# A transformer block on eight cores: the 8-bit rounding all on the vector engine, a merged query-key weight, and a new order of vector steps

## The chip, the cores and the metric

The kernel runs on the 8 cores of one Trainium2 chip. Each core takes one sequence of 256 tokens by 256 features and runs the whole block on it; the weights are the same on each core, and the cores do not talk to each other. The metric is device time in microseconds of the slowest core. The engines of a core are TensorE (PE), VectorE (DVE), ScalarE (ACT), GpSimd (POOL) and SyncE (SP, which only issues loads and stores here).

## The reference

```
x = x + attn_a(layernorm(x))       # ln1, 16 heads of 16 with one shared k and v, causal; wo; ln2, MLP 256-1024-256 with gelu
x = x + ffn(layernorm(x))          # down(silu(gate(x)) * up(x)), inner width 768
x = x + attn_b(layernorm(x))       # one head of width 256, no mask
x = x + ffn(layernorm(x))          # the same ffn weights again

ffn:    wq = w.astype(float8_e4m3fn).astype(float32);  y = (x @ wq) * scale
attn_b: q, k, v = split(x @ w_qkv.T + b_qkv);  softmax(q @ k.T / sqrt(256)) @ v @ w_out.T + b_out
```

## The kernel before

A value in 32 bits is split into a high part, which TensorE takes in one fast pass (type fp32r), and a low part, the rest. A product of two split values is three fast products, hi x hi, hi x lo and lo x hi. ACT makes the high parts by a copy and DVE the low parts by a subtraction. TensorE can also take raw 32-bit tiles, in more passes.

Each engine runs the steps of one hand-written list, ORDER, from first to last, and takes from each step its own part. Steps are named with a half (128 tokens) or a unit: bn, var, ln (statistics, variance, normalised rows hn), tr (transposes of hn), k, q, selk, selq, sm, mt, st, pv, ta, nrm, ts (first attention), wo, fc, proj (MLP), gu, down and gv, dv (the two FFNs), sc and res (scale and residual), kb, qb, vw, sb, pt, out (second attention), and warm.n (matmuls on zeros that keep TensorE busy; WARM gives bank and count). wvo multiplies w_v and w_out ahead of time, so that vw gives values that have w_out in them. BANK gives each step its PSUM banks; `emptied` on PE waits for the last reader of a bank. POOL computes rstd in the var steps by a power, and it is on the way of every layer norm.

Beside the list, weights are prepared at fixed places. DVE_PREP, ACT_PREP and POOL_PREP name, for a step, what the engine does right behind it:

- An 8-bit weight (gate, up, down) is rounded to the grid of float8 in halves 0 and 1 (128 x 768 each), by stages: m takes the exponent (L636), g makes the rounding number (L641), s adds it (L645), b takes it away again, c clamps and writes the fp32r tile (L649). Stages m, g, s, c are DVE's; stage b is POOL's (L424), so that c on DVE waits for POOL. One tile, grid, serves all three weights: m of up waits for b of gate, m of down for b of up (GRID_BEFORE).
- A 32-bit weight is split by ACT, hi (L490) and minus the weight (L493); then a DMA of POOL adds the raw weight to it, which leaves the low part (SHIFTED_LO, L413): wo, wfc, wproj, wvb, wout, wqkb.

POOL also adds residual bases: base[2] in step fc (L454) for res2, wvo_lo and bvo in ln3.1 (L460, L463), base[4] in step qb (L469) for out.

In the second attention kb and qb make k and q (12 products each, three for each 128 by 128 block), ACT and DVE split them with their biases (L525, L713), vw makes the values, sb the scores, DVE the maximum of a row (L812) and its negative (L813), ACT the exponential (L607).

Of the kernel before, what the change touches and what calls it, by code (L numbers as in the profile page):

```python
# [103 lines left out]
CHUNKS = {"gate": 2, "up": 2, "down": 2, "wfc": 4, "wproj": 4, "wqkb": 2}  # L104


def build(nc, x, columns, rows, wq, wkv, wo, wfc, wproj, w_qk_t, w_v, w_out_t, gate_w, up_w, down_w, out):
    ctx = ExitStack()
    with ctx:
# [117 lines left out]
        SPLITS = ("tr1", "ts", "tr2", "tr3", "tr4", "tr5", "qb", "kb", "vw", "pt")  # L227
# [982 lines left out]
```

## Time and profile before

| | us |
|---|---|
| runs shown, median (range) | 106.73 (106.39 to 107.07) |
| profiled execution, its own time | 106.82 |
| its span on the slowest core (core 1) | 105.1 |
| spans of the eight cores | 101.9 to 105.1 |

| engine | busy us | share | instructions |
|---|---|---|---|
| PE | 87.1 | 83% | 553 |
| DVE | 79.9 | 76% | 179 |
| ACT | 62.8 | 60% | 131 |
| POOL | 43.8 | 42% | 59 |

Times in the trace count from the start of the span. The ends of PE's rows are modelled and overlap the next; what counts there is the distance from start to start. A row can merge several instructions, "x3" behind it is their number, and "[1.30 <-PE bank L986]" says that the engine stood idle so long before it and what ended that. Spans on POOL are rough.

### The profile page before, as it was taken

Reading aid. Unit: us, or ns where it says so; the run is one execution under the profiler, and the core shown is the slowest. Engines: PE = TensorE matmul, PEld = TensorE weight load, DVE = VectorE, ACT = ScalarE, POOL = GpSimd, SP = SyncE. Lnnn points to the kernel's source line nnn. Section 1 sums busy time; section 2 is a strip of 40 time slices with the busy share of each in tenths; the row PEclk is TensorE's granted clock in tenths of the full one; section 3 lists DMA queues with packets and bytes.
Section 4 is the critical chain, followed back from the end, with each engine's and each line's share of the span. In section 5 each row is a group of like instructions: output and inputs, shape, how many; then the busy total and the mean of one; then the engine's idle time right before and its main releaser. Section 6 shows DMA issues by size and latency. Waiting matters only on the chain.

```text
span 105.1 us, 1694 instructions; the slowest of 8 cores (101.9 to 105.1 us)
## 1 busy us (share of the span) xinstructions
PE 87.1 (83%) x553; PEld 64.5 (61%) x553; DVE 79.9 (76%) x179; ACT 62.8 (60%) x131; POOL 43.8 (42%) x59
## 2 busy tenths in 40 slices
PE   5951998997895499249999988999969979999970
PEld 2220886664432285028999985997627967479960
DVE  4393888994969959879999995799873676738961
ACT  4307395789989397318799725766413648138700
POOL 6345850345899303990796322680072000400000
PEclk9999999999999859985999999999999999999998
DMA  2889999999700890395047190000000000000002
GB/s 75 115 140 234 299 362 357 297 276 304 257 19 0 176 206 17 75 215 109 0 79 127 22 181 0 6 0 0 0 0 0 0 6 0 3 0 0 6 0 100
DMA packets 6297, 10.67 MB, mean 102 GB/s; under 512 B 784, under 2 KB 4112, under 8 KB 6288
## 3 DMA queue, kind: packets, MB, share of 16 engines
q1 hardware_dynamic: 5136, 7.15, 24.0%
q0 software_dynamic: 1152, 3.41, 16.8%
q8 instruction: 5, 0.08, 0.3%
q14 instruction: 4, 0.03, 0.1%
HBM read 6.88 MB, written 0.26 MB: 68 GB/s over the span
## 4 chain that ended last, share of the span: by engine, by line
PE 35%; DVE 31%; issue 10%; POOL 8%; ACT 7%; DMA 6%; SPq 1%; POOLq 1%; DVEq 0%; ACTq 0%
PE bank L840 22%; DMA wq_raw<-in_wq 6%; DVE hn L692 5%; DVE grid L636 4%; POOL rstd L433 3%; PE bank L893 3%; DVE qst L782 3%; ACT probs L566 3%; POOL gate_raw L424 2%; PE bank L915 2%; DVE wfc_raw L791 2%; POOL probs L476 2%; DVE grid L641 2%; ACT in_full L513 2%; DVE bnst L676 2%
## 5 line engine op out<-in xcount | busy, mean ns | idle before, releaser
L893 PE MATMUL bank<-zeros_b 128*128 128x512 bf16 x67 | 20.4, 443 | 1.1 <-DVE zeros_b L651 1.1
L433 POOL TENSOR_TENSOR rstd<-veps,neg_half 128x1 f32<-128x1 f32 x10 | 6.1, 612 | 26.9 <-DVE veps L687 26.9
L893 PEld LDWEIGHTS bank<-zeros_b 128*128 128x128 bf16 x67 | 7.0, 110 | 8.1 <-issue 3.1
L760 DVE TENSOR_REDUCE m<-bank 128x2 f32<-128x512 f32 (+1 forms) x12 | 7.5, 683 | 0.8 <-PE bank L977 0.7
L791 DVE SCALAR_TENSOR_TENSOR wfc_raw<-bank,columns,wproj_raw 128x256 f32<-128x256 f32 x12 | 5.8, 480 | 2.6 <-ACT wproj_raw L600 2.1
L600 ACT ACTIVATE wproj_raw<-bank,columns 128x256 f32<-128x256 f32 x12 | 5.7, 474 | 3.1 <-PE bank L840 2.8
L534 ACT ACTIVATE in_hi<-bank 128x256 fp32r<-128x256 f32 x6 | 2.3, 384 | 8.1 <-PE bank L915 8.1
L566 ACT ACTIVATE probs<-bank 128x512 f32<-128x512 f32 x12 | 6.5, 600 | 0.5 <-PE bank L1003 0.3
L476 POOL TENSOR_SCALAR_AFFINE_SELECT probs<-probs 128x512 f32<-128x512 f32 x6 | 4.6, 793 | 3.9 <-ACT probs L566 3.9
L796 DVE TENSOR_TENSOR qst<-wfc_raw,mid_hi 128x256 fp32r<-128x256 f32 x12 | 6.0, 499 | 0.3 <-ACT mid_hi L604 0.3
L604 ACT ACTIVATE mid_hi<-wfc_raw 128x256 fp32r<-128x256 f32 x12 | 5.0, 414 | 1.9 <-DVE wfc_raw L791 1.9
L424 POOL TENSOR_TENSOR up_raw<-up_raw,grid 128x768 f32<-128x768 f32 x2 | 4.5, 2266 | 3.1 <-DVE up_raw L645 3.1
L915 PE MATMUL bank<-ident,hn 128*128 128x128 f32 x16 | 3.4, 296 | 2.8 <-DVE hn L692 2.7
L840 PE MATMUL bank<-down_8bit,mid_hi 128*128 128x256 f32 x24 | 5.6, 288 | 0.2 <-ACT mid_hi L604 0.2
L692 DVE TENSOR_SCALAR hn<-wo_raw,mv,rstd 128x256 f32<-128x256 f32 x4 | 4.9, 1235 | 0.9 <-POOL rstd L433 0.9
L840 PE MATMUL bank<-down_8bit,qst 128*128 128x256 f32 x24 | 5.5, 283 | 0.0
L915 PEld LDWEIGHTS bank<-ident,hn 128*128 128x128 f32 x16 | 1.7, 141 | 6.2 <-DVE hn L692 4.1
L1003 PE MATMUL bank<-qst,kst 128*128 128x512 f32 x12 | 4.8, 460 | 0.8 <-DVE qst L740 0.4
L424 POOL TENSOR_TENSOR down_raw<-down_raw,grid 128x768 f32<-128x768 f32 x2 | 4.1, 2042 | 2.9 <-DVE down_raw L645 2.8
L513 ACT ACTIVATE in_full<-bank,columns 128x128 f32<-128x128 f32 x6 | 2.4, 453 | 4.7 <-PE bank L910 3.5
L594 ACT ACT_TABLE_LOAD x4 | 5.1, 1283 | 0.1
L840 PE MATMUL bank<-in_hi,wfc_hi 128*128 128x256 f32 x16 | 4.9, 334 | 0.0
(214 smaller groups left out, 289.4 us busy)
## 6 DMA issues: line engine op xcount, KB each, us to landing
wfc_raw<-in_wfc SPq DMA_DIRECT2D x1, 1024.0 KB, 12.2
wproj_raw<-in_wproj SPq DMA_DIRECT2D x1, 1024.0 KB, 15.7
wfc_lo<-wfc_raw POOLq DMA_DIRECT2D x2, 512.0 KB, 5.0
wproj_lo<-wproj_raw POOLq DMA_DIRECT2D x2, 512.0 KB, 5.5
gate_raw<-in_gate_w SPq DMA_DIRECT2D x1, 768.0 KB, 10.1
up_raw<-in_up_w SPq DMA_DIRECT2D x1, 768.0 KB, 13.0
down_raw<-in_down_w SPq DMA_DIRECT2D x1, 768.0 KB, 18.1
rows<-in_rows SPq DMA_DIRECT2D x1, 512.0 KB, 7.1
```

The costliest lines, as they stand in the source:

```text
L424: pool.tensor_tensor(chunk(raw[name], n), chunk(raw[name], n), grid_chunk(n), ALU.subtract)\
L433: pool.tensor_tensor(rstd[:, i, c:c + 1], veps[:, i, c:c + 1], neg_half[:, :], ALU.pow)\
L476: pool.affine_select(out=blocks(probs[i][:, r, :], 4), in_=blocks(probs[i][:, r, :], 4), compare_op=ALU.is_ge, fill=0.0, base=0, pattern=[ ...
L566: act.activation(probs[i][:, r, :], bank(step, i, r)[:, :], ACT.Exp, scale=HD ** -0.5)\
L600: act.activation(silu[:, S * t:S * t + S], bank(step, i, 2 * t)[:, 0:S], ACT.Silu, scale=col["gate_scale"][:, t:t + 1]).then_inc(silu_ok, 1)
L692: dve.tensor_scalar(hn[:, i, :], src[:, i, :], mv[:, i, 0:1], rstd[:, i, (n == 1):(n == 1) + 1], ALU.subtract, ALU.mult).then_inc(normed[i ...
L760: dve.reduce_max(dst, src, axis=AX_X).then_inc(max_ok[i], 1)
L791: dve.scalar_tensor_tensor(out=full[:, f], in0=bank(step, i, 2 * t + 1)[:, 0:S], scalar=col["up_scale"][:, t:t + 1], in1=silu[:, f], op0=A ...
L796: dve.tensor_tensor(mid_lo[:, t - 1, :], full[:, S * t - S:S * t], mid_hi[:, t - 1, :].bitcast(F32), ALU.subtract).then_inc(fuse_lo, 1)
L840: ins = pe.matmul(o, sta, mov, start=(first and n == 0), stop=(last and n == len(products) - 1))
L893: pe.matmul(bank(step, i)[:, :], zeros_b[:, :], zeros_b[:, :].unsqueeze(1).broadcast_to([P, 4, P]), start=True, stop=True)
L915: ins = pe.transpose(bank(step, i)[:, P * k:P * k + P], src[:, P * k:P * k + P], ident[:, :])
```

## The change

The rounding number is made negative, so that DVE can do stage b itself, and POOL does no stage b any more. up rounds in a second grid (the tile of probs0), so m of up waits for nothing. The order of DVE's stages, and where the list of ORDER places them, changes. The weights wvb, wout and wqkb are no longer split. PE transposes wq and wk of the second attention (step tw), multiplies them raw into one matrix (mqk), and splits that; step g is one projection of the tokens by it, and the scores are g times the tokens themselves. What the biases bring is put in by two columns (shift, cq). wvo is multiplied raw, too, in three parts. DVE does wvo's low part. POOL's base adds wait for the low parts of the transposes (split_lo).

```diff
-ROUNDER = 1.5 * 2.0 ** 20
+MINUS_ROUNDER = -1.5 * 2.0 ** 20
 ORDER (the lines that differ)
-    pv.0 raw.0 pv.1 pv.2 ta.0 raw.1 ta.1 warm.2 nrm.0 nrm.1 ts.0 ts.1 warm.3
-    wo.0 bn2.0 wo.1 var2.0 bn2.1 var2.1 ln2.0 ln2.1 warm.4 tr2.0 warm.5 tr2.1 warm.6
-    fc.0 proj.0 wvo.0.0 res2.0 bn3.0 var3.0 res2.1 bn3.1 ln3.0 var3.1 ln3.1 tr3.0 wvo.0.1 tr3.1 warm.7
-    gu.0 down.0 sc3.0 res3.0 sc3.1 bn4.0 res3.1 var4.0 bn4.1 var4.1 ln4.0 ln4.1 warm.8 tr4.0 warm.9 tr4.1 warm.10
-    kb.0 qb.0 vw.0 vw.1 sb.0 sb.1 pt.0 pt.1 out.0 bn5.0 out.1 ...
+    pv.0 raw.0 pv.1 pv.2 ta.0 raw.1 ta.1 tw.0 warm.2 nrm.0 nrm.1 ts.0 ts.1 warm.3
+    wo.0 bn2.0 wo.1 var2.0 bn2.1 var2.1 ln2.0 ln2.1 mqk.0 warm.4 tr2.0 wvo.0.0 tr2.1 wvo.0.1 warm.5
+    fc.0 proj.0 warm.6 res2.0 bn3.0 var3.0 res2.1 bn3.1 ln3.0 var3.1 ln3.1 tr3.0 wvo.0.2 tr3.1 warm.7
+    gu.0 down.0 sc3.0 res3.0 sc3.1 bn4.0 res3.1 var4.0 bn4.1 var4.1 ln4.0 ln4.1 warm.8 tr4.0 warm.9 tr4.1 cq.0
+    g.0 cq.1 vw.0 sb.0 sb.1 vw.1 warm.10 pt.0 pt.1 out.0 bn5.0 out.1 ...
-WARM = [(0, 10), (2, 4), (0, 3), (0, 3), (0, 9), (5, 1), (0, 4), (0, 3), (7, 11), (5, 1), (0, 3), ...
+WARM = [(0, 10), (2, 4), (5, 3), (0, 3), (0, 3), (0, 1), (0, 5), (0, 3), (7, 11), (5, 1), (6, 1), ...
-ACT_PREP = {..., "ts.1": [wproj0 to wproj3], "tr2.1": ["wvb0", "wout0"], "fc.0": ["wqkb0", "wqkb1"]}
+ACT_PREP = {..., "ts.1": [wproj0 to wproj3]}
-DVE_PREP = {"var1.1": ["wkv"], "q.0": ["gate.m0", "gate.m1", "gate.g0"], "mt.2": ["gate.s0", "gate.g1", "gate.s1"],
-            "raw.0": ["gate.c0", "up.m0", "up.g0"], "nrm.1": ["up.s0"], "ts.1": ["gate.c1"],
-            "tr2.1": ["up.m1", "up.g1", "up.s1", "up.c0", "down.m0", "down.g0", "down.s0"],
-            "fc.0": ["up.c1", "down.m1", "down.g1"], "var3.1": ["down.c0"], "tr3.1": ["down.s1"],
+DVE_PREP = {"var1.1": ["wkv"], "sm.2": ["gate.m0", "gate.m1", "gate.g0"],
+            "mt.2": ["gate.s0", "gate.g1", "gate.b0", "gate.s1"],
+            "raw.0": ["gate.b1", "up.m0"], "nrm.1": ["up.g0", "up.s0"], "ts.1": ["gate.c0", "up.b0", "gate.c1"],
+            "tr2.1": ["up.m1", "up.g1", "up.c0", "up.s1", "down.m0", "up.b1", "down.g0", "down.s0"],
+            "fc.0": ["up.c1", "down.b0", "down.m1", "down.g1"], "ln3.0": ["down.s1"], "tr3.1": ["down.b1", "down.c0"],
             "gu.0.2": ["down.c1"]}
-POOL_PREP = {"var1.1": ["wq0"], "vp.0": ["wo0"], "st.1": ["gate.b0"],
-             "pv.1": ["gate.b1"], "raw.1": ["wfc0", "wfc1"], "var2.1": ["wproj0", "wproj1", "up.b0"],
-             "fc.0": ["up.b1", "wvb0", "wout0", "down.b0", "wqkb0"], "var3.1": ["down.b1"]}
+POOL_PREP = {"var1.1": ["wq0"], "vp.0": ["wo0"], "raw.1": ["wfc0", "wfc1", "wproj0"], "fc.0": ["wproj1"]}
 BANK: tw in (0, 1), mqk in 3, wvo in (4, 4, 2), g in (2, 3), cq.0 and cq.1 in 6
@@ gpsimd, step fc: base[2]
+                    for j in range(HALVES):
+                        pool.wait_ge(*split_lo("tr2", j))
@@ gpsimd, ln3.1: wvo_lo is gone; bvo and base[4] now in step g
+                    for j in range(HALVES):
+                        pool.wait_ge(*split_lo("tr4", j))
@@ scalar
+                if key == ("nrm", 1):
+                    for r in range(2):
+                        act.wait_ge(*done(("tw", 0), r))
+                        act.activation(chunk(wqk, r), bank("tw", 0, r)[:, :], ACT.Copy).then_inc(wqk_ok, 1)
+                if step == "mqk": ...            # copy to mqk hi
+                if step == "wvo" and parts == [1]: ...  # copy to wvo_hi
                 if key == ("tr3", 1):
-                    act.activation(wvo_full, bank("wvo", 0)[:, :], ACT.Copy).then_inc(wvo_full_ok, 1)
+                    act.activation(shift[:, :], bank("wvo", 0, 2)[:, H:H + 2 * KT + 1], ACT.Copy).then_inc(shift_ok, 1)
@@ vector
                 if stage == "s":
-                    dve.tensor_tensor(whole, whole, g, ALU.add).then_inc(summed8[name], 1)
+                    dve.tensor_tensor(whole, whole, g, ALU.subtract).then_inc(summed8[name], 1)
+                if stage == "b":
+                    dve.wait_ge(summed8[name], n + 1)
+                    dve.tensor_tensor(whole, whole, g, ALU.add).then_inc(rounded8[name], 1)
+                    if step == "tr2":            # behind the low parts: mqk lo from its bank, 128x512
+                    if key == ("vw", 1):         # DVE itself copies the high part
+                if step == "wvo" and parts == [1]: ...  # wvo_lo from its bank, 128x512
+                if key == ("gu", 0): ...         # z_parts: two steps of 128x2
+                if step == "cq": ...             # cq from its bank and shift, 128x1
                 if step == "sb":
-                    dve.tensor_scalar(nmb, mb, -(H ** -0.5), None, ALU.mult)
+                    dve.tensor_scalar(mbc, mb, cq, -(H ** -0.5), ALU.add, ALU.mult)
+                    dve.scalar_tensor_tensor(out=nmb, in0=cq, scalar=H ** -0.5, in1=mbc, op0=ALU.mult, op1=ALU.add)
-                if key == ("ln1", 1):
+                if key == ("bn1", 0):
                     select()
@@ tensor
                 wvo, parts 0 and 1: two raw products of 256 columns each (before: 12 split ones, and two raw for bvo)
+                wvo, part 2: two raw products of 256 columns (bvo) and ten of one column (shift)
+                tw: eight transposes of raw wqkb;  mqk: four raw products of 256 columns
-                kb, qb: 12 products each
+                g: 12 products with mqk hi and lo;  cq: four products of two columns for each half
```

## Rows read from the trace of the kernel before

**Rows 1.** The page, part 2: granted TensorE clock in 40 slices, in tenths.
```profile
PEclk9999999999999859985999999999999999999998
```
**Rows 2.** The chain of waits, in order of time: start us, us, what.
```profile
42.41 3.71 DVE hn L692
...
57.40 1.28 DVE qst L782 x2
...
60.16 0.43 DVE gate_raw L777
...
74.30 0.43 DVE base L803
...
79.93 5.87 PE bank L840 x48
...
91.56 0.42 DVE hn L692
...
101.20 0.43 DVE base L803
```
**Rows 3.** The timeline, DVE and POOL, 28 to 63 us: start, us, instruction.
```profile
28.80 4.30 POOL L424 TENSOR_TENSOR gate_raw<-gate_raw,grid 128x768 f32<-128x768 f32 x2
...
31.36 2.16 DVE L649 TENSOR_SCALAR gate_8bit<-gate_raw 128x768 fp32r<-128x768 f32 x1 [1.00 <-POOL gate_raw L424]
...
37.50 0.55 DVE L649 TENSOR_SCALAR gate_8bit<-gate_raw 128x768 fp32r<-128x768 f32 x1
...
43.48 2.43 POOL L424 TENSOR_TENSOR up_raw<-up_raw,grid 128x768 f32<-128x768 f32 x1
...
45.25 2.11 POOL L454 TENSOR_TENSOR base<-base,wo_raw 128x256 f32<-128x256 f32 x2
...
49.46 0.96 DVE L645 TENSOR_TENSOR up_raw<-up_raw,grid 128x768 f32<-128x768 f32 x1
...
62.18 0.40 DVE L692 TENSOR_SCALAR hn<-gate_raw,mv,rstd 128x256 f32<-128x256 f32 x1
```
**Rows 4.** The timeline, ACT and DVE, 24 to 40 us.
```profile
24.11 5.04 ACT L566 ACTIVATE probs<-bank 128x512 f32<-128x512 f32 x9
...
25.73 0.70 DVE L740 TENSOR_SCALAR qst<-bank 32x512 fp32r<-32x512 f32 x1 [1.30 <-PE bank L986]
...
31.05 0.60 ACT L580 ACTIVATE att_raw<-bank 128x512 f32<-128x512 f32 x1 [0.39 <-PE bank L1021]
...
34.15 0.62 ACT L493 ACTIVATE wfc_lo<-wfc_raw 128x512 fp32r<-128x512 f32 x1
...
36.74 0.38 ACT L534 ACTIVATE ao_hi<-bank 128x256 fp32r<-128x256 f32 x1 [0.54 <-PE bank L915]
...
39.30 0.42 DVE L777 TENSOR_TENSOR wo_raw<-bank,base 128x256 f32<-128x256 f32 x1 [1.25 <-PE bank L840]
```
**Rows 5.** The timeline, DVE, POOL and ACT, 47 to 87 us.
```profile
47.60 0.76 DVE L706 TENSOR_TENSOR in_lo<-in_full,in_hi 128x256 fp32r<-128x256 f32 x2
...
63.76 0.41 DVE L692 TENSOR_SCALAR hn<-gate_raw,mv,rstd 128x256 f32<-128x256 f32 x1 [0.44 <-POOL rstd L433]
...
77.92 1.45 POOL L469 TENSOR_TENSOR y<-gate_raw,probs 128x256 f32<-128x256 f32 x2
...
77.98 0.81 DVE L692 TENSOR_SCALAR hn<-gate_raw,mv,rstd 128x256 f32<-128x256 f32 x1 [0.45 <-POOL rstd L433]
...
86.46 0.47 ACT L607 ACTIVATE base<-bank,nmb 128x256 f32<-128x256 f32 x1
```
**Rows 6.** The timeline, PE: transposes behind an idle stretch; raw products of 256 columns.
```profile
35.34 0.44 PE L915 MATMUL bank<-ident,wq_raw 128*128 128x128 f32 x2 [2.33 <-DVE wq_raw L769]
...
62.91 1.03 PE L840 MATMUL bank<-wout_raw,columns 128*128 128x256 f32 x4
```
**Rows 7.** DMA issues: out<-in, queue, count, KB each, us from issue to landing.
```profile
wproj_lo<-wproj_raw POOLq DMA_DIRECT2D x2, 512.0 KB, 5.5
...
wqkb_lo<-wqkb_raw POOLq DMA_DIRECT2D x1, 512.0 KB, 4.6
```

More of the change, by code:

```diff
@@ L185, in build @@
         mid_lo = qst
-        qkb_hi, qkb_lo = (mid_hi[:, 4 * n:4 * n + 4, :] for n in range(2))
-        wvo_hi, wvo_lo, wvo_full, bvo = kst, mid_lo[:, MT_FF:, :], probs[0][:, 0, :], probs[0][:, 1, 0:H]
+        g_hi, g_lo = (mid_hi[:, KT * n:KT * n + KT, :] for n in range(2))
+        wqk = sb("wqk", [P, 2 * KT, H])
+        wvo_hi, wvo_lo = (sb(f"wvo_{part}", [P, KT, H], F32R) for part in ("hi", "lo"))
+        bvo = probs[1][:, 1, 0:H]
+        grids = [grid, probs[0][:, :, :].rearrange("p a n -> p (a n)")]
+        shift = sb("shift", [P, 2 * KT + 1])
+        z_parts = sb("z_parts", [P, KT, 2], F32R)
+        cq = sb("cq", [P, HALVES])
+        mbc = sb("mbc", [P, HALVES])
         vw_hi, vw_lo = w["wo"]
@@ L226, in build @@
         pe_done, hi_made, lo_made = halves("pe_done"), halves("hi_made"), halves("lo_made")
[L227 removed]
+        SPLITS = ("tr1", "ts", "tr2", "tr3", "tr4", "tr5", "g", "vw", "pt")
         AFFINE = ("tr1", "tr2")
@@ L629, in prepare @@
                 name, stage, n = part[:-3], part[-2], int(part[-1])
-                whole, g = chunk(raw[name], n), grid_chunk(n)
+                whole, g = chunk(raw[name], n), grid_chunk(name, n)
                 if stage == "m":
@@ L778, in _ @@
                         .then_inc(cur_ok[n][i], 1)
+                if step == "wvo" and parts == [1]:
+                    dve.wait_ge(wvo_hi_ok, 1)
+                    dve.tensor_tensor(flat(wvo_lo), bank(step, i)[:, :], flat(wvo_hi).bitcast(F32), ALU.subtract)\
+                        .then_inc(wvo_ok, 1)
+                if key == ("gu", 0):
+                    dve.wait_ge(shift_ok, 1)
+                    z = shift[:, KT:2 * KT]
+                    dve.tensor_copy(z_parts[:, :, 0], z).then_inc(z_hi_ok, 1)
+                    dve.wait_ge(z_hi_ok, 1)
+                    dve.tensor_tensor(z_parts[:, :, 1], z, z_parts[:, :, 0].bitcast(F32), ALU.subtract).then_inc(z_ok, 1)
+                if step == "cq":
+                    dve.wait_ge(*done(key))
+                    dve.tensor_scalar(cq[:, i:i + 1], bank(step, i)[:, 0:1], bank(step, i)[:, 1:2],
+                                      shift[:, 2 * KT:], ALU.add, ALU.add).then_inc(cq_ok[i], 1)
                 if step == "fc":
@@ new lines, in _ @@
+                        ins.then_inc(pe_done[0], 1)
+                if step == "tw":
+                    pe.wait_ge(loaded["wqkb"], 16)
+                    for r in range(2):
+                        emptied(step, i, r)
+                        for b in range(2):
+                            c = P * (2 * r + b)
+                            for a in range(KT):
+                                ins = pe.transpose(bank(step, i, r)[:, H * b + P * a:H * b + P * a + P],
+                                                   raw["wqkb"][:, a, c:c + P], ident[:, :])
+                        ins.then_inc(pe_done[0], 1)
@@ L1058, in _ @@
+                if step == "mqk":
+                    emptied(step, i)
+                    pe.wait_ge(wqk_ok, 2)
+                    for t in range(KT):
+                        ins = accumulate([(bank(step, i)[:, H * t:H * t + H], wqk[:, k, P * t:P * t + P],
+                                           wqk[:, KT + k, :]) for k in range(KT)])
+                    ins.then_inc(pe_done[0], 1)
                 if step == "vw":
@@ L1136, in _ @@
                         ins.then_inc(pe_done[j], 1)
-                if step in QKV_AT:
-                    need("wqkb")
+                if step == "g":
+                    pe.wait_ge(mqk_ok, 1)
                     for r in range(KT):
                         emptied(step, i, r)
-                        both([features("wqkb", P * (QKV_AT[step] + r), bank(step, i, r)[:, 0:S])], "tr4", key)
+                        both([features("mqk", P * r, bank(step, i, r)[:, 0:S])], "tr4", key)
+                if step == "cq":
+                    pe.wait_ge(z_ok, 1)
+                    pe.wait_ge(*split_lo("tr4", i))
+                    emptied(step, i)
+                    accumulate([(bank(step, i)[:, 0:2], part[:, k, tokens(i)], z_parts[:, k, :])
+                                for part in (in_hi, in_lo) for k in range(KT)]).then_inc(pe_done[i], 1)
                 if step == "sb":
```

137 lines of the change are left out of this document (79 added, 58 removed).

## The prediction

> **What bounds the kernel now.** I read the page first: no engine is busy for the whole span, so none is the bound by its sum, and the clock row shows two dips, to 0.5 in the slices around 38 and 48 us, where TensorE falls to its lower level (1.2 GHz) after standing idle [rows 1]. Then the chain of waits, to see who holds the end up: its largest single piece that is no matmul is one normalisation, hn of ln2.1, with 3.71 us [rows 2]. The same instruction takes 0.40 us in ln3 [rows 3], so some 3.3 us are a wait inside it. The timeline of POOL shows what runs there meanwhile: the rounding add up.b0, 2.43 us [rows 3]. It is a pattern: a tensor_scalar between two SBUF tiles that meets a POOL tensor_tensor ends about when that one ends. gate.c0 takes 2.16 us beside gate.b1 and gate.c1 0.55 us with POOL quiet [rows 3]; there are three such places in all. POOL's add of a 128x768 chunk costs 2.1 to 2.4 us; the same kind of add on DVE, stage s, costs 0.96 us [rows 3].
>
> **The change part by part.** All times below are on the clock of the profiled execution (span 105.1 us, run 106.82 us, so 1.7 us lie around the span; the median of the runs shown is 106.73 us).
>
> *End of attention, 24 to 40 us.* gate.m0, m1, g0 move from q.0 to behind sm.2, so they stand in front of DVE's negation for mt.2 at 25.73 us, ahead of which DVE stood idle 1.30 us [rows 4]. Three such steps take 1.7 us (0.55 each), and one may meet a POOL mask; the negation starts 0.4 to 0.8 us late, I take 0.6. ScalarE's exponentials run without a gap from 24.11 [rows 4], the last four need that negation, so att_raw of raw.1 moves from 31.05 to 31.65 us. Then come, on ScalarE in order, the six wfc copies (starts 0.52 apart, 31.05 to 34.15 [rows 4]) and, new, the two copies of the transposed weights (same size, 1.04 us) ahead of ts. ts.1's copy thus starts at 36.6, before it was 36.74 [rows 4]: gate.b on POOL no longer delays nrm, but what it frees is used up by ScalarE's queue. Behind ts.1's subtraction DVE now has gate.c0, up.b0, gate.c1 (0.5 + 0.9 + 0.55) instead of gate.c1 alone, so the add of wo.0 stays near 39.4 us, before 39.30 [rows 4]. This stretch gains nothing.
>
> *ln2 to the first MLP product.* up.b0 is gone from POOL and the two base adds wait for tr2's splits, so hn of ln2.1 costs 0.41: it ends at about 43.0 instead of 46.12 us. wproj0's DMA stands ahead of the rstd of var2 on POOL, but its copies are done at 39.1 and the statistics follow wo.0's add at 39.4, so the issue has more than 1 us of its own. PE gets in the way a little: mqk uses wo.0's bank and starts at about 39.8. It is four products of raw 32-bit tiles of 256 columns; the only such row is x4 records in 1.03 us for two products [rows 6], 0.24 us a record, so mqk costs 1.9, the three filler matmuls 0.65, and wvo.0.0 another 0.95 between tr2.0 and tr2.1. tr2.1 then starts at 43.6, 0.5 us after its input. The rest up to the end of in_lo takes 2.1 us as before; in_lo ends at 45.7, before at 48.36 us [rows 5]: gain 2.65 us.
>
> *MLP, where DVE is the queue.* From in_lo to the add of res2.0 (60.16 [rows 2]) DVE took 11.8 us before. After, in order: mqk's low part 0.62; a wait for the base adds on POOL, which now run just here: they take 1.45 us together undisturbed [rows 5] and 2.1 disturbed [rows 3], and the first tensor_scalar arrives 0.6 us after they begin, so 0.5 to 1.5, I take 0.9; eight steps on up and down, five at 0.47 to 0.59 and three at 0.9, 5.25; wvo's low part, 0.62; four mid_lo at 0.64 [rows 2], 2.55; up.c1, down.b0, down.m1, down.g1, 2.5. Sum 12.45 us, res2.0 at 58.15: of 2.65 us gained 2.0 are left. The three new adds here cost DVE about what the waits for POOL cost it. PE follows: fc's 48 products, from 45.3, end at 51; proj needs wvo's low part (same bank 4), at 53.1, and wproj1's DMA, issued behind the base adds at 47.2 to 47.9 and landing 4.6 to 5.5 us later [rows 7], 51.8 to 53.4. From 53.1 its 48 products at 0.118 to 0.122 [rows 2] end at 58.8, before DVE's res2.1 at 59.4. So the DMA costs nothing by the middle value, and 0.3 us of PE slack at the bound.
>
> *ln3.* down.s1 stands between hn of ln3.0 and the statistics of half 1, in place of down.c0 which lay under the wait for rstd: +0.9 us, so hn of ln3.1 comes at 62.65, before 63.76 [rows 5]. PE now runs wvo.0.2 between tr3.0 and tr3.1: 0.95 us as above plus ten products of one column, 20 records. No row shows these; the floor is nothing on the path (hn comes 2.5 us after tr3.0 begins), the ceiling the 0.24 us of a 256-column record, 4.7 us. A record of one column has a weight load and next to no streaming, nearer to a transpose (two in 0.44 us with their latency [rows 6]); I take 0.09 from start to start, 1.8 us, and tr3.1 waits 0.5 us. Gain left 0.6. (The Trainium skill, TensorE: Matmul & The Clock Gate, section LDWEIGHTS, puts a load of 128 columns at 107 ns, an estimate of 2.1 us for the twenty and a sum 0.3 us longer.)
>
> *FFN.* From hn of the second half to the first scaled add takes 63.76 to 74.30 in the first FFN and 91.56 to 101.20 in the second [rows 2, 5]: 10.55 against 9.65, the same work, but the first has three POOL operations beside it (down.b1, wvo_lo, bvo). All leave that stretch. DVE gets down.b1, down.c0 and two tiny steps ahead of it, 0.6 us more than before, which the PE-bound loop can absorb. Gain 0.8 (bounds 0.4 and 0.9), in all 1.4.
>
> *ln4.* The base4 adds move behind tr4's splits; hn of ln4.1 costs 0.81 beside them [rows 5] against 0.40: gain 0.4. In their new place they meet DVE only in operations on PSUM, which show no stretch in the rows.
>
> *Second attention.* 12 + 12 products for k and q become 12 for g, plus two small ones of four records, and vw.1 goes behind sb.1. From the first products (79.93 [rows 2]) to the second exponential (86.46 [rows 5]) it was 6.5 us. After, at 0.118 a product: g 1.4, cq.1 0.2, vw.0 0.7, which makes 2.3; g's low part is ready at 2.5, as ACT and DVE follow the last g product by 0.5 us each; sb.0 ends at 3.1, sb.1 at 3.8; DVE's max of half 1 begins at 4.0 and two tiny steps with their waits follow, for which I allow 0.2 more than before: exponential at 4.9. Gain 1.6. vw.1's copy on DVE, 0.8 us, lies under the exponentials; without that cover it would cost as much.
>
> Sum: 2.65 - 0.65 - 0.9 - 0.5 + 0.8 + 0.4 + 1.6 = 3.4 us; 106.8 - 3.4 = 103.4 us. select moved behind bn1.0 is nothing: it sat, and sits, under a wait for a DMA.
>
> **The rivals.** *(a) DVE loses less:* if the base adds do not hold DVE (-0.9), the one-column products hide (-0.5) and the negation for mt.2 is not late (-0.6), 101.4 us. For it: operations on PSUM are not held. *(b) wproj_lo late:* if POOL cannot write wproj1's descriptors while up.m1, g1, c0 run on DVE (1.6 us), it lands at 53.4 to 55.0 and proj ends up to 1.9 us later, of which 0.6 is slack: 104.7 us, with 52 to 54 us empty on PE. Against it: wqkb's DMA, issued in the midst of such steps, landed in 4.6 us [rows 7]. (This is the rule of the Trainium skill, SBUF — State Buffer, section "SBUF: two separate sides": a DVE operation in a two-port mode locks GpSimd out of writing descriptors. The trace of before does not show it.) *(c) No gain by the adds:* DVE's own adds, six of 0.9 us, cost all that the waits gave, or the one-column products cost 0.24 us a record; then 2.0 to 2.9 us of the sum go: 105.4 to 106.3 us, no change. For it: DVE is the queue in the MLP. *(d) Slower:* TensorE falls to 1.2 GHz in the 2 us that it stands before proj, and the sparse work of ln3 behind it doesn't bring it back. Each product of 256 columns then costs 0.21 instead of 0.12 us: proj's 48 add 4.5 us, less 0.6 of slack, 107.3 us, and the 48 of gu as much again, 111.8; it is slower than before from some 43 such products on, by over 2% from 66 on, and I take 109.5. For it: the clock did fall after an idle stretch of 2.33 us ahead of ts [rows 1, 6]. Against it: it was back within two slices of 2.6 us, and 3 us low cost only 1.35 us, of which 0.6 is slack.
>
> **How the numbers follow.** My sum, 102.3 to 104.6: 0.58; (a) 0.16; (b) 0.10; (c) 0.11; (d) 0.05. A change under 2% (below 104.6 to 108.9 us) is about what a measurement of this kernel cannot tell from none. (a) and nearly all of the sum's case are faster by over 2%, also half of (b): 0.77; same 0.18; slower 0.05. The range 101.5 to 105.4 us takes in (a), the sum, (b) and the near end of (c).
>
> **What would show it.** Right: hn of ln2.1 near 0.4 us; no L424-like POOL add; ts.1's copy on ScalarE near 36.6 and wo.0's add near 39.4; in_lo of tr2 near 45.7; res2.0 near 58; the second exponential 4.9 us after g begins; sc3 10 us or less after hn of ln3.1. Wrong: wo.0's add over 1 us away from 39.4 either way (ScalarE's queue misjudged), proj starting after 54 us, tr3.1 over 1 us behind its hn, a low clock in proj.

## The result and the profile after

The changed kernel took 104.13 us (median of 11 runs, 103.29 to 105.72), the kernel before 107.93 us beside it (10 runs, 106.15 to 110.25). The ratio of the comparable runs is 0.9744, 95% interval 0.9698 to 0.979. On the 106.8 us of the prediction that is 104.1 us (103.6 to 104.6): faster by 2.7 us where 3.4 were forecast. The profiled execution took 105.38 us (span 103.7) and is among the longer ones, because its slowest core, core 2, began late and also lost time to the clock, as follows.

Cores begin at different times (the first exponential of the first attention starts at 19.8 to 22.9 us), so both kernels are compared from that exponential on. All columns are starts in us after it, read from the timelines; the first two are the slowest core of each kernel, the third a core of the same execution of the changed kernel whose clock stayed up.

| mark | before, core 1 | after, core 2 | after, core 1 | predicted gain | gain on core 2 / core 1 |
|---|---|---|---|---|---|
| negation for mt.2 | 3.83 | 4.43 | 4.43 | -0.6 | -0.60 / -0.60 |
| add of wo.0 | 17.40 | 17.21 | 17.22 | 0 | 0.19 / 0.18 |
| end of in_lo, tr2 (input of the MLP split) | 26.46 | 23.21 | 23.23 | 2.65 | 3.25 / 3.23 |
| add of res2.0 | 38.26 | 36.20 | 35.03 | 2.0 | 2.06 / 3.23 |
| hn of ln3.1 | 41.86 | 40.87 | 39.39 | 1.1 | 0.99 / 2.47 |
| first gu product | 43.33 | 43.38 | 41.90 | 0.6 | -0.05 / 1.43 |
| sc3 (end of the first FFN) | 52.40 | 51.57 | 50.11 | 1.4 | 0.83 / 2.29 |
| second exponential of attention b | 64.56 | 62.01 | 60.53 | 3.4 | 2.55 / 4.03 |
| last residual | 80.55 | 78.12 | 76.57 | 3.4 | 2.43 / 3.98 |

Six of the eight cores went as core 2 (last residual at 78.0 to 78.2), two as core 1. Core 2 also began 1.0 us later than core 1 of before (22.91 against 21.90), so of its 2.43 us the span shows 1.4.

The row of wo.0 hides two opposite effects, and so do the 3.98 us. On core 1 of before TensorE's clock fell to its lower level (1.2 GHz) at 36.07 us, behind the 2.33 us that TensorE stood ahead of ts [rows 6], and DVE stood 1.25 us for wo's products [rows 4]. Seven of the eight cores of before had a fall there, 12.9 to 15.1 us after the exponential. Core 7 had none, and its add of wo.0 starts 16.01 us after its exponential (at 20.27) and not 17.40. The timeline of the kernel before, core 7:

```profile
36.28 0.42 DVE L777 TENSOR_TENSOR wo_raw<-bank,base 128x256 f32<-128x256 f32 x1
39.30 0.41 DVE L692 TENSOR_SCALAR hn<-wo_raw,mv,rstd 128x256 f32<-128x256 f32 x1 [0.45 <-POOL rstd L433]
40.39 2.42 POOL L424 TENSOR_TENSOR up_raw<-up_raw,grid 128x768 f32<-128x768 f32 x1
40.74 2.98 DVE L703 CAST in_hi<-in_full 128x256 fp32r<-128x256 f32 x1 [0.19 <-ACT in_full L513]
```

The changed kernel has the eight transposes of tw in that place, and no core of it or of the runs E2 to E12 below fell there. So its own steps delay wo's add by 1.2 us, 0.60 of it through the negation, and the fall that is gone, 1.4 us on core 1, covers it. Core 7 of before ends at 78.95, so against a core without that fall the cores of the changed kernel without one gain 2.4 us and not 4.0. That the transposes are what keeps the clock up there is not shown: no run takes them away alone.

The timeline of the changed kernel, core 2, DVE and POOL, from wo to ln3:

```profile
40.12 0.42 DVE L810 TENSOR_TENSOR wo_raw<-bank,base 128x256 f32<-128x256 f32 x1
43.13 0.41 DVE L718 TENSOR_SCALAR hn<-wo_raw,mv,rstd 128x256 f32<-128x256 f32 x1 [0.45 <-POOL rstd L448]
45.36 0.76 DVE L732 TENSOR_TENSOR in_lo<-in_full,in_hi 128x256 fp32r<-128x256 f32 x2
46.26 1.75 POOL L471 TENSOR_TENSOR base<-base,wo_raw 128x256 f32<-128x256 f32 x2 [3.16 <-DVE in_lo L732]
46.64 0.77 DVE L658 TENSOR_SCALAR probs<-up_raw 128x768 int32<-128x768 int32 x1
47.45 0.98 DVE L663 TENSOR_SCALAR probs<-probs 128x768 f32<-128x768 f32 x1
47.95 1.07 POOL L434 DMA_DIRECT2D wproj_lo<-wproj_raw  x1
52.52 0.68 DVE L815 TENSOR_TENSOR wvo_lo<-bank,wvo_hi 128x512 fp32r<-128x512 f32 x1
53.12 2.49 DVE L832 TENSOR_TENSOR qst<-wfc_raw,mid_hi 128x512 fp32r<-128x512 f32 x4
59.11 0.42 DVE L810 TENSOR_TENSOR gate_raw<-bank,base 128x256 f32<-128x256 f32 x1 [1.10 <-PE bank L894]
63.78 0.41 DVE L718 TENSOR_SCALAR hn<-gate_raw,mv,rstd 128x256 f32<-128x256 f32 x1 [0.66 <-POOL rstd L448]
66.18 0.43 DVE L757 TENSOR_TENSOR in_lo<-bank,in_hi 128x256 fp32r<-128x256 f32 x1 [1.66 <-ACT in_hi L547]
78.15 0.41 DVE L718 TENSOR_SCALAR hn<-gate_raw,mv,rstd 128x256 f32<-128x256 f32 x1 [0.44 <-POOL rstd L448]
```

hn of ln2.1 takes 0.41 us where it took 3.71 [rows 2], hn of ln4.1 0.41 instead of 0.81 [rows 5]. The base adds now hold the two tensor_scalars of up at 46.64 and 47.45, which take 1.75 us together instead of 1.1. DVE's idle time ahead of res2.0, 1.10 us, waits for proj; core 1 has none there. The same stretch on PE, and the second attention:

```profile
53.30 0.36 PE L894 MATMUL bank<-wproj_hi,mid_hi 128*128 128x256 f32 x1 [1.89 <-DMA wproj_lo<-wproj_raw]
53.97 0.28 PE L894 MATMUL bank<-wproj_lo,mid_hi 128*128 128x256 f32 x1
54.87 0.41 PE L894 MATMUL bank<-wproj_hi,mid_hi 128*128 128x256 f32 x1
55.08 0.41 PE L894 MATMUL bank<-wproj_lo,mid_hi 128*128 128x256 f32 x1
62.30 1.03 PE L894 MATMUL bank<-wout_raw,columns 128*128 128x256 f32 x4
63.16 1.84 PE L894 MATMUL bank<-columns,wqk 128*128 128x1 f32 x16
64.86 0.58 PE L894 MATMUL bank<-columns 128*128 128x1 f32 x4
65.31 0.41 PE L969 MATMUL bank<-ident,hn 128*128 128x128 f32 x2
79.62 0.37 PE L894 MATMUL bank<-in_hi,mqk_hi 128*128 128x256 f32 x1
```

From start to start a product of proj takes 0.12 us at 53.9 and 0.21 us from 54.2 on: TensorE is at its lower level (1.2 GHz). The view by windows shows it (columns: window, its length, busy us and count of PE, of its weight loads, of DVE, ACT and POOL, then the granted clock and the DMA):

```profile
54.00:56.00 2.00, 2.00 (x13) 2.00 (x12) 2.00 (x5) 0.46 (x2) 0.00 (x0) 0.54 0.00 0
56.00:58.00 2.00, 2.00 (x13) 2.00 (x13) 1.97 (x4) 0.00 (x0) 0.00 (x0) 0.61 0.00 0
58.00:60.00 2.00, 2.00 (x20) 2.00 (x19) 0.86 (x3) 0.00 (x0) 0.00 (x0) 1.00 0.00 0
```

It costs core 2 1.17 us at res2.0 and 1.55 us at the end against core 1. In the kernel before, each core showed one or two such falls, all at 33 to 50 us, among them those ahead of wo named above; these are gone from the changed kernel.

The first FFN gained 0.88 us (first gu product to sc3: 9.07 before, 8.19 after on core 2). Rows of the kernel before that were not shown, from the timeline of POOL and DVE inside that FFN, say where it was lost:

```profile
68.29 1.48 POOL L460 TENSOR_TENSOR qst<-probs,kst 128x512 fp32r<-128x512 f32 x1
68.94 1.12 DVE L796 TENSOR_TENSOR qst<-wfc_raw,mid_hi 128x256 fp32r<-128x256 f32 x1
69.74 0.92 POOL L463 TENSOR_TENSOR probs<-probs,rows 128x256 f32<-128x256 f32 x1
69.98 1.09 DVE L649 TENSOR_SCALAR down_8bit<-down_raw 128x768 fp32r<-128x768 f32 x1
```

and of the changed kernel the same two DVE operations, with POOL empty:

```profile
69.10 0.42 DVE L846 TENSOR_TENSOR qst<-wfc_raw,mid_hi 128x256 fp32r<-128x256 f32 x1
70.27 0.55 DVE L675 TENSOR_SCALAR down_8bit<-down_raw 128x768 fp32r<-128x768 f32 x1
```

0.70 and 0.54 us are lost beside wvo_lo and bvo on POOL (and 0.30 on a tensor_tensor of the same kind at 67.91, 0.71 us, beside down.b1). From hn of ln3.1 to sc3 the first FFN now takes 10.70 us; less the 1.04 us that tr3.1 waits (E5 below) that is the 9.65 us of the second FFN. Not only a tensor_scalar is held: the first is a tensor_tensor between SBUF tiles.

### The profile page after: what moved, and what is told of

The parts are those of the page before. It is cut to its first block and busy times, and to the rows that moved or that the text cites. A ratio compares the mean times of both kernels' runs of the same rounds, so it can differ in the third digit from the quotient of the medians.

```text
span 103.7 us, 1735 instructions; the slowest of 8 cores (100.3 to 103.7 us)
## 1 busy us (share of the span) xinstructions
PE 89.8 (87%) x574; PEld 68.7 (66%) x574; DVE 77.5 (75%) x192; ACT 58.4 (56%) x123; POOL 26.8 (26%) x49
## 5 line engine op out<-in xcount | busy, mean ns | idle before, releaser
L947 PE MATMUL bank<-zeros_b 128*128 128x512 bf16 x60 | 18.3, 438 | 2.1 <-DVE zeros_b L677 1.1
L947 PEld LDWEIGHTS bank<-zeros_b 128*128 128x128 bf16 x60 | 6.1, 108 | 8.6 <-issue 2.8
L894 PE MATMUL bank<-wproj_hi,mid_hi 128*128 128x256 f32 x16 | 5.1, 336 | 1.9 <-DMA wproj_lo<-wproj_raw 1.9
L846 DVE TENSOR_TENSOR qst<-wfc_raw,mid_hi 128x256 fp32r<-128x256 f32 x12 | 5.0, 417 | 0.3 <-ACT mid_hi L626 0.2
L894 PEld LDWEIGHTS bank<-wproj_hi,mid_hi 128*128 128x128 f32 x16 | 3.9, 241 | 2.1 <-DMA wproj_lo<-wproj_raw 2.1
L894 PE MATMUL bank<-wproj_lo,mid_hi 128*128 128x256 f32 x16 | 5.1, 332 | 0.0
L894 PE MATMUL bank<-in_hi,gate_8bit 128*128 128x256 f32 x24 | 4.9, 286 | 0.0
L894 PE MATMUL bank<-in_hi,up_8bit 128*128 128x256 f32 x24 | 4.8, 282 | 0.0
```

The source lines that it names most:

```text
L846: dve.tensor_tensor(mid_lo[:, t - 1, :], full[:, S * t - S:S * t], mid_hi[:, t - 1, :].bitcast(F32), ALU.subtract).then_inc(fuse_lo, 1)
L894: ins = pe.matmul(o, sta, mov, start=(first and n == 0), stop=(last and n == len(products) - 1))
L947: pe.matmul(bank(step, i)[:, :], zeros_b[:, :], zeros_b[:, :].unsqueeze(1).broadcast_to([P, 4, P]), start=True, stop=True)
```

## The experiments

Marks are again us after the first exponential; "no fall" means a core whose clock stayed at 1.00 up to there.

**Who holds hn: POOL's adds or POOL's other work.** E1 is the kernel before with one rounding add moved out of the way.

```diff
-"var2.1": ["wproj0", "wproj1", "up.b0"], "fc.0": ["up.b1", ...
+"var2.1": ["wproj0", "wproj1"],          "fc.0": ["up.b0", "up.b1", ...
```


> The kernel before, with one edit: POOL does the add up.b0 behind its base adds in step fc, no longer right behind rstd of var2.1 and the two wproj DMAs. Theory (a POOL add between SBUF tiles holds a DVE tensor_scalar that meets it): hn of ln2.1 falls from 3.70 to 0.41 to 1.2 us, unless it now meets a base add; what is left of the stall comes back on later tensor_scalars (up.m1, up.g1, up.c0 wait for POOL), so that the run gains 0 to 1 us. Rival (the issue of the two wproj DMAs on POOL holds hn): hn stays at 1.8 us or more, as long as the two issues take.

Ratio to before 1.0028 (0.9976 to 1.008). hn of ln2.1 fell to 0.41 us on two cores and 0.97 on six, with two wproj issues of POOL beside it, so it was not the DMA issues alone that had held it, but the add behind them. The hold came back one step later. The timeline of E1, core 1:

```profile
41.42 0.97 DVE L692 TENSOR_SCALAR hn<-wo_raw,mv,rstd 128x256 f32<-128x256 f32 x1 [0.45 <-POOL rstd L433]
42.52 2.00 POOL L454 TENSOR_TENSOR base<-base,wo_raw 128x256 f32<-128x256 f32 x2
43.41 3.03 DVE L703 CAST in_hi<-in_full 128x256 fp32r<-128x256 f32 x1 [0.19 <-ACT in_full L513]
43.90 2.39 POOL L424 TENSOR_TENSOR up_raw<-up_raw,grid 128x768 f32<-128x768 f32 x1
```

The cast ends at 46.44, just behind the add's 46.29. The same happened without an edit on core 7 of before, where hn took 0.41 us and the cast 2.98. Moving the add gains nothing; it has to go.

E2 is the changed kernel with stage b back on POOL; the negative rounding number and all else stay.

```diff
-"gate.b0", "gate.b1", "up.b0", "up.b1", "down.b0", "down.b1" in DVE_PREP
+POOL_PREP: "st.1": ["gate.b0"], "pv.1": ["gate.b1"], "var2.1": ["up.b0"],
+           "fc.0": ["wproj1", "up.b1", "down.b0"], "var3.1": ["down.b1"]
```


> The changed kernel, but stage b of the rounding is back on POOL at the places where the kernel before had it (up.b0 right behind rstd of var2.1). Theory: hn of ln2.1, or the conversion behind it, takes about 3 us again; gate.c0 and the first step of down are held for some 1.5 us each; DVE has six adds of 0.9 us less to do. The time is 2 to 3 us above the changed kernel, near that of before. Rival (DVE's own adds cost what the waits for POOL cost, and the gain is the second attention and the first FFN alone): within 0.8 us of the changed kernel.

Ratio 0.9993 (0.9948 to 1.0038): the time is that of before again. The timeline of E2, core 2:

```profile
39.77 2.41 DVE L725 TENSOR_SCALAR hn<-wo_raw,mv,rstd 128x256 f32<-128x256 f32 x2 [0.27 <-POOL rstd L455]
40.10 1.92 POOL L446 TENSOR_TENSOR up_raw<-up_raw,probs 128x768 f32<-128x768 f32 x1
48.04 2.08 POOL L446 TENSOR_TENSOR up_raw<-up_raw,probs 128x768 f32<-128x768 f32 x1 [0.86 <-DVE up_raw L674]
48.46 2.08 DVE L670 TENSOR_SCALAR grid<-grid 128x768 f32<-128x768 f32 x1
51.61 1.83 POOL L446 TENSOR_TENSOR down_raw<-down_raw,grid 128x768 f32<-128x768 f32 x1 [1.49 <-DVE down_raw L674]
52.05 3.75 DVE L839 TENSOR_TENSOR qst<-wfc_raw,mid_hi 128x512 fp32r<-128x512 f32 x4
61.55 1.80 POOL L446 TENSOR_TENSOR down_raw<-down_raw,grid 128x768 f32<-128x768 f32 x1
61.61 1.89 DVE L725 TENSOR_SCALAR hn<-gate_raw,mv,rstd 128x256 f32<-128x256 f32 x1 [0.66 <-POOL rstd L455]
```

The held hn end 0.15 us behind POOL's adds (the first row merges the two halves; the second half takes 1.89 us, with no DMA issue ahead of the add, and not the 3.71 of before). DVE, without its own adds, brings wo's add 0.9 us earlier (16.33), so in_lo is where it was (23.32). E2 loses its time behind that: the grid step takes 2.08 us instead of 0.55, the four mid_lo 3.75 instead of 2.49, hn of ln3.1 1.89 instead of 0.41. proj opens 0.9 us later (31.28 against 30.40), and on cores that had not fallen res2.0 comes 1.25 us and the first gu product 1.70 us later than in the changed kernel (43.60 against 41.90). The other 1.0 of the 2.7 us go with the clock: each core of E2 fell at least once, the slowest one twice in proj and gu. The gains that do not hang on stage b stayed: the FFN took 8.2 us on the two cores without a fall in it (9.7 on the others), and sc3 to the second exponential 10.4 us, as in the changed kernel. E2 runs down.b1 ahead of the FFN, so it does not tell what down.b1 cost there.

E3 lets POOL's base adds go at once, beside hn.

```diff
-                    for j in range(HALVES):
-                        pool.wait_ge(*split_lo("tr2", j))
```


> The changed kernel, but POOL's base adds of step fc do not wait for the low parts of tr2. Theory: the first base add starts beside hn of ln2.1 and holds it for one add, hn 1.1 to 1.9 us in place of 0.41; the two steps behind mqk's low part are no longer held (0.77 and 0.98 fall to 0.55) and wproj1's DMA lands some 2 us earlier, but proj still waits for wvo's low part; in all 0 to 0.8 us slower than the changed kernel. Rival (the place of the base adds is nothing): hn stays at 0.41 and the time is that of the changed kernel.

Ratio 0.9714 (0.9612 to 0.9815). hn costs 0.81 on all cores and in_lo does not move (23.21); proj opens 0.69 us and res2.0 comes 0.69 us earlier (34.34), as the two held tensor_scalars are free again. So, against what was expected, the new waits for split_lo cost more in DVE's queue than they save at hn, by 0.7 us where no clock falls. The 0.4 us more at hn cost nothing, because tr2.1 stands behind mqk and wvo.0.0 on TensorE (in the changed kernel it starts at 44.15, 0.61 us behind hn's end). The timeline of E3, core 2:

```profile
41.05 1.46 POOL L469 TENSOR_TENSOR base<-base,wo_raw 128x256 f32<-128x256 f32 x2
41.11 0.81 DVE L716 TENSOR_SCALAR hn<-wo_raw,mv,rstd 128x256 f32<-128x256 f32 x1 [0.45 <-POOL rstd L448]
```

**The prices of the moves.** E4 puts gate.m0, m1 and g0 back at q.0, ahead of the negation for mt.2.

```diff
-DVE_PREP = {..., "sm.2": ["gate.m0", "gate.m1", "gate.g0"],
+DVE_PREP = {..., "q.0": ["gate.m0", "gate.m1", "gate.g0"],
```


> The changed kernel, but gate.m0, m1 and g0 stand behind q again, as before. Theory (they make DVE's negation for mt.2 late, PE and ACT follow, and ACT's queue carries that to ts): PE no longer stands idle 1.00 us ahead of st.2, ts.1's high part and the add of wo.0 come 0.7 to 1.0 us earlier from the first exponential on, and the run is 0.7 to 1.0 us shorter. Rival (the stretch is bound by the stages behind raw.0 on DVE): wo.0's add does not move, no gain.

Ratio 0.9773 (0.9682 to 0.9865). Every mark from the negation (3.83) to the last residual without a fall (75.95) is 0.60 to 0.62 us earlier. That is the number that the prediction took for the negation's delay. Nothing behind it takes the 0.6 us up again, so by the marks this part of the change is a plain loss (the ratio does not show it).

E5 puts wvo.0.2, with the one-column products, ahead of proj.

```diff
-    fc.0 proj.0 ... tr3.0 wvo.0.2 tr3.1 warm.7
+    fc.0 wvo.0.2 proj.0 ... tr3.0 tr3.1 warm.7
```


> The changed kernel, but PE's wvo.0.2 (two raw products and ten of one column) stands between fc and proj, where PE waits 2.1 us, and no longer between tr3.0 and tr3.1, where it makes tr3.1 1.1 us late. Theory: it takes 3.0 us (0.95 + 20 records at 0.105); proj opens 0.9 us later, gu follows hn of ln3.1 by 1.5 us again instead of 2.5, and PE has no idle stretch there, so proj runs at the upper clock on all cores; the time of the slowest core falls by 0.4 us (no core dips) to 1.9 us. Rival (the clock falls for what comes before, whatever PE does in front of proj): a stretch of products at 0.21 us stays on most cores, gain 0 to 0.4 us.

Median 104.56 us (4 runs, no ratio). From hn of ln3.1 to the first gu product it takes 1.47 us instead of 2.51, so tr3.1's wait behind these products is 1.04 us. But proj opens 0.96 later and the end without a fall, 76.5, is the same: given back. TensorE has no empty place ahead of proj here, and yet three cores fell in proj, which the theory had excluded.

E6 puts vw.1 in front of the scores again.

```diff
-    g.0 cq.1 vw.0 sb.0 sb.1 vw.1 warm.10
+    g.0 cq.1 vw.0 vw.1 sb.0 sb.1 warm.10
```


> The changed kernel, but vw.1 stands ahead of sb.0 again, on PE and DVE. Theory (its place is worth its six products and its two DVE steps): the second exponential comes 0.7 to 0.8 us later behind hn of ln4.1, 7.5 us instead of 6.76, and the time is 0.7 us longer. Rival (the merged weight alone gives the gain of the second attention): no change.

Ratio 0.9761 (0.9676 to 0.9845); from hn of ln4.1 to the second exponential 7.56 us instead of 6.76, 0.8 more, and the end without a fall 77.30 instead of 76.57.

**What opens proj.** The profile names the DMA of wproj_lo for PE's 1.89 us. By the trace that DMA landed 4.63 us behind its issue, at 52.6, and wvo's low part on DVE ended at 53.20, 0.1 us before proj. E7 issues it in var2.1; E8 also puts DVE's work on up and down behind wvo's low part.

```diff
-POOL_PREP = {..., "fc.0": ["wproj1"]}
+POOL_PREP = {..., "var2.1": ["wproj1"]}
E8 also:
-            "tr2.1": ["up.m1", "up.g1", ...
+            "warm.5": ["up.m1", "up.g1", ...
```


> The changed kernel, but POOL issues wproj1's DMA right behind rstd of var2.1 instead of behind the base adds, so beside hn of ln2.1. Theory (wvo's low part on DVE and the DMA release proj at the same time, within 0.1 us): the DMA lands 4 us earlier, proj opens at the same place as before, 7.2 us behind in_lo, no gain. Rival 1 (the DMA holds proj, as the profile names it): proj opens up to 2 us earlier. Rival 2 (the issue on POOL holds a tensor_scalar): hn of ln2.1 takes over 0.8 us.

> As b2, and DVE makes wvo's low part ahead of its eight rounding steps instead of behind them. Theory: proj opens as soon as fc ends, 5.1 us behind in_lo, but then waits for the low parts of gelu, which DVE makes behind its rounding steps; DVE still comes to res2.0 11.9 us behind in_lo, so a core that ran proj at the upper clock gains nothing; a core that dipped gains the dip, 1.2 us, if the idle 2.1 us were its cause. Rival (proj's opening is the bound): res2.0 comes up to 2 us earlier on all cores.

E7: ratio 0.9597 (0.9494 to 0.9699), on four runs; proj opens at 30.37 (30.40 in the changed kernel), so it was wvo's low part on DVE that held it. hn, with the DMA's issue right beside it, takes 0.41 us:

```profile
41.07 0.88 POOL L434 DMA_DIRECT2D wproj_lo<-wproj_raw  x1
41.15 0.41 DVE L718 TENSOR_SCALAR hn<-wo_raw,mv,rstd 128x256 f32<-128x256 f32 x1 [0.45 <-POOL rstd L448]
```

The end without a fall is 76.53, not earlier, so that whatever its ratio has over the changed kernel's would have to come from fewer falls (three cores in its profile, all in gu); four runs don't show that. E8: ratio 0.9737 (0.9623 to 0.9851); proj opens 2.05 us earlier (28.35), and res2.0 only 0.36 (34.67): DVE's list, not TensorE, sets that stretch. None of E8's cores fell in proj, seven of eight fell in ln3 or gu.

**The clock.** E9 adds matmuls on zeros in two empty places of TensorE, E12 also fills the one ahead of wo.

```diff
-WARM = [..., (5, 1), (0, 3)]
+WARM = [..., (5, 1), (0, 3), (0, 5), (7, 8)]
-    ... ln2.1 mqk.0 warm.4 ...      fc.0 proj.0 warm.6
+    ... ln2.1 warm.14 mqk.0 warm.4 ... fc.0 warm.15 proj.0 warm.6
E12 also: warm.3 from (0, 3) to (7, 8)
```


> Thirteen more matmuls on zeros in two places where TensorE stands in the changed kernel: five between wo.1 and mqk (1.18 us empty at 39.4 to 40.6 us), eight between fc and proj (1.89 us empty ahead of 53.3). Marks count from the first exponential. Theory: the fall to the lower clock, seen in proj on six of eight cores and worth 1.5 us each, follows from what TensorE left empty before it; then all eight cores stay at 1.00 up to gu, res2.0 comes at 35.0 on each and the last residual at 76.6 on each (now 78.1 on the six, 76.6 on the two), and the median over the runs is about 1.2 us shorter than the changed kernel's. Rival: the clock falls for another reason (one that the cores share, or the heavy work itself), so that these matmuls take no fall away or add some: still some cores at 78.1, median within 0.5 us of the changed kernel's. The other cost expected is small: proj may open up to 0.2 us later, as the last matmul on zeros ends near 53.1.

> As the thirteen matmuls on zeros alone, with warm.3 made eight matmuls on another bank instead of three that wait for ScalarE's copy of wqk, so that the 0.99 us empty ahead of wo are filled too. Theory: if the two places alone leave some cores with a fall, this leaves fewer; if they leave none, this changes nothing (last residual 76.6 on each core). wo may begin 0 to 0.2 us later. Rival: the fall has another reason, and more work on TensorE leaves it or makes it more frequent.

E10 joins the moves of E3, E4 and E7; E11 is E10 with E9's matmuls.

> Three moves that have each been run alone, together: gate.m0, m1 and g0 back at q.0, POOL's base adds without the wait for tr2's low parts, wproj1's DMA in var2.1. If their effects add: negation for mt.2 at 3.83 us after the first exponential (now 4.43), in_lo at 22.6 (now 23.2), proj opens at 29.1 (now 30.4; -0.6 from the first, -0.7 from the second), res2.0 at 33.7, the last residual at 75.3 on a core without a fall of the clock (now 76.6) and 76.8 on one with it. Rival: the two gains are the same slack of DVE counted twice, last residual at 75.9. The median over runs lies 0.5 to 1.3 us below the changed kernel's, depending on how many cores fall.

> The three moves and the thirteen matmuls on zeros together. Theory (empty stretches of TensorE bring the fall): all cores at 1.00, last residual at 75.3 on each, and the median 1.2 us below that of the three moves alone, some 2.5 us below the changed kernel's. Rival (the fall has another reason): no difference from the three moves alone beyond 0.5 us.

| | ratio to before | empty ahead of proj, us | cores that fall in proj | in ln3 or gu | end, no fall / fall |
|---|---|---|---|---|---|
| changed kernel | 0.9744 (0.9698 to 0.979) | 1.89 | 6 | 0 | 76.6 / 78.1 |
| E9 | 0.9715 (0.9647 to 0.9782) | filled | 0 | 4 | 76.6 / 78.0 |
| E12 | 0.9686 (0.9596 to 0.9777) | filled | 0 | 6 | 76.5 / 78.0 |
| E10 | 0.9694 (0.9611 to 0.9778) | 1.22 | 0 | 5 | 76.8 / 78.3 |
| E11 | 0.9736 (0.9645 to 0.9827) | filled | 0 | 3 | 77.1 / 78.5 |
| E3 | 0.9714 (0.9612 to 0.9815) | 1.22 | 0 | 6 | 75.9 / 77.3 |

The matmuls on zeros end the falls in proj and not the falls: in E9, E11 and E12 they come some 10 us later, in ln3 or gu, at the same 1.5 us. The theory held for the place and fell for the time. Over the profiled executions, cores fell in proj 15 times in 40 where TensorE stood empty for 1.84 us or more ahead of it (the changed kernel, E2, E4, E6, E7; E7 had none), and 0 times in 48 where that place was shorter, filled with zeros, or gone (E3, E8 to E12). E5, which fills it with the raw and one-column products, had three falls in eight, so the empty place is not shown to be the cause. Nor are the falls in gu only moved ones: with the place empty E2 had six, E7 three, E4 and E6 one each. In E12, core 1, the fall follows the one-column products (58.8 to 61.1 us) and the filler; the view by windows:

```profile
60.00:61.00 1.00, 1.00 (x12) 1.00 (x11) 0.19 (x1) 0.00 (x0) 0.00 (x0) 1.00 0.00 0
61.00:62.00 1.00, 1.00 (x8) 0.49 (x7) 0.15 (x1) 0.57 (x3) 0.00 (x0) 1.00 0.00 0
62.00:63.00 1.00, 1.00 (x6) 1.00 (x6) 1.00 (x2) 0.16 (x1) 0.00 (x0) 0.53 0.00 0
```

But they can't be the only reason: in E5, without them there, four cores still fell in gu, behind 1.78 us in which TensorE stood between tr3.0 and tr3.1, and the three in proj came about 1 us behind them. What would keep all eight cores up stays open.

E10 also missed: its three gains did not add. hn of ln2.1 took 2.39 us on all eight cores, and in_lo came at 24.1 instead of 22.6. The timeline of E10, core 2:

```profile
39.93 0.88 POOL L434 DMA_DIRECT2D wproj_lo<-wproj_raw  x1
40.01 2.39 DVE L716 TENSOR_SCALAR hn<-wo_raw,mv,rstd 128x256 f32<-128x256 f32 x1 [0.45 <-POOL rstd L448]
40.56 1.68 POOL L469 TENSOR_TENSOR base<-base,wo_raw 128x256 f32<-128x256 f32 x2
```

The DMA issue alone beside hn costs nothing (E7), the base adds alone 0.4 us (E3); the issue with the adds right behind it costs 2.0, and hn ends 0.16 us behind the second add. Why hn is not done before the adds begin is open. It bears on the 3.71 us of before as well, which have the same form, two issues and then an add (0.41 on core 7 with the same order): how much of them the issues brought is not separated. No version was clearly faster than the changed kernel: the intervals of E3, E4, E6 and E8 to E12 overlap its own, and E7's touches it.

## Why the prediction was right, and where it was wrong

The sign, and the reason for it, held: hn of ln2.1 is at 0.41, and with stage b back on POOL (E2) the held steps return and cost 1.70 us by the first gu product, 2.7 in the time. The time came 0.7 us above the forecast (104.1 by the ratio against 103.4), inside the range. On the cores whose clock stayed up the gain was 3.98 us, 0.6 more than the sum; the fall of the clock took 1.5 of it back on the other six, and one such core sets the time. That the total came so near is in part luck: the base of the sum, core 1 of before, holds a fall of its own that is gone now, 1.4 us, and the sum has a term for neither fall. Step by step:

- **End of attention.** The negation came 0.60 late, the two copies ahead of ts moved as said, and wo's add came at 39.1 on the clock of before (17.21 after an exponential at 21.90) where 39.4 was forecast. DVE's three steps reach it without idle time, as the prediction had it. But "gains nothing" is a balance: the change costs 1.2 us here, and the 39.30 of before held the fall of the clock.
- **ln2 to the first product: 3.25, not 2.65.** hn's gain was right. TensorE sets the rest, as tr2.1 follows mqk and wvo.0.0 with no idle time in front of it; on the clock of before mqk starts at 39.58 and tr2.1 at 43.14, where 39.8 and 43.6 were forecast, and from there to in_lo it takes 1.97 us and not 2.1.
- **DVE's queue in the MLP: 11.8 us, not 12.45** (in_lo's end to res2.0, core 1). The wait for the base adds was taken as 0.9 and is 0.65 (1.75 less 1.1 us; E3, without it, saves 0.69). The other 0.4 us are steps that take a little less from start to start than their rows last: mqk's low part 0.52 where 0.62 was summed, four mid_lo 2.40 where it was 2.55 (51.30 to 53.70 on core 1), the four steps behind them 2.40 where it was 2.5. DVE's own adds cost what they were priced at, 0.87 us each from start to start where 0.9 was taken. That the stretch is DVE's was right (E8).
- **proj's opening** was forecast at 53.1 by wvo's low part and 51.8 to 53.4 by the DMA, and came at 52.29 on the clock of before (30.39 after the exponential), 0.8 us earlier, as in_lo did by 0.6 and DVE's queue by 0.2. wvo's low part opened it, as forecast (E7). Rival (b), a late wproj_lo, did not come: landing took 4.6 us. The issue at 47.95, beside tensor_scalars between SBUF tiles, took 1.07 us, and that of wproj0 at 40.25, beside the add of wo.0 and its statistics, 0.86: 0.2 us more and not the 1.6 of that rival. The Trainium skill, SBUF — State Buffer, section "SBUF: two separate sides", has a two-port DVE operation lock GpSimd out of writing descriptors. The runs here show at most that 0.2 us of it.
- **The clock in proj: no term in the sum.** This is the step that failed. Its place was in rival (d), a fall after the 2 us of standing ahead of proj, at a chance of 0.05, and that rival missed the size: some 16 products at 0.21 us, not proj's 48 and gu's as well. That the standing is the cause is not shown (three cores of E5 fell there without it). The loss is 1.17 us at res2.0 and 1.5 at the end, not 4 or more. The right form was a small term with a fair chance on each core, and the slowest of eight decides.
- **tr3.1's wait: 1.04 us, not 0.5.** The twenty one-column records take 0.105 us from start to start (16 in 1.70 us), where 0.09 was taken. The Trainium skill, TensorE: Matmul & The Clock Gate, section LDWEIGHTS, has 107 ns for a load of 128 columns, which the row agrees with; the sum by it was 0.3 us longer. The other 0.3 us is hn itself: its end comes 2.17 us after tr3.0 begins (62.02 to 64.19), not 2.5, so there is less to hide behind.
- **FFN: 0.88, forecast 0.8**, and by the cause forecast, POOL's operations beside it: the two FFNs now take the same time. How the gain divides between down.b1, wvo_lo and bvo no run separates; in the rows wvo_lo and bvo held DVE longer (0.70 and 0.54 us against 0.30).
- **ln4 and second attention: 1.74 together, not 2.0** (sc3 to the second exponential 12.16 before, 10.42 on core 1). From g's first product to the exponential it took 5.3 us (79.62 to 84.92), forecast 4.9. vw.1's 0.8 us under the exponentials is what E6 measured.

Rival (a) held in none of its three parts: the base adds did hold DVE (0.65), the one-column products did not hide (1.04) and the negation was late (0.60). Rival (c) fell with E2: without DVE's own adds there is no gain.

Of the signs of being wrong two came true, tr3.1 more than 1 us behind its hn (1.12, from 64.19 to 65.31) and a low clock in proj. One sign of being right failed: sc3 came 10.70 us behind hn of ln3.1 and not 10 or less; the sum itself gave 10.25 there, as tr3.1's wait lies inside that stretch. And the reading of the chain was loose: its longest piece that is no matmul is the first load of wq, 6.08 us at 2.19, and hn is the longest behind it.

## What to carry to other kernels

Where an engine's operation takes several times its usual time, look for another engine's operation that ends when it ends; moving that one only moves the hold (E1), taking it away gains (E2), and what still has to run there is better put beside work that doesn't set the end. A wait that the profile puts on one releaser may be held by another, so that removing the named one gains nothing (E7). Before a stretch is called unchanged, look at a core whose clock did not fall in it: core 7 of before shows a loss of 1.2 us that core 1 hides. On eight cores a loss of 1.5 us that comes on some cores only belongs in the sum nearly in full, as the slowest sets the time.
